# Message stage of a graph network on one core: GpSimd's four operations of a chunk released after the running sums instead of before them

### What does this kernel compute?

```python
msg_t = sum over r of einsum('ei,hio->eho', where(etype == r, h_t[src], 0), rel_weight[r])
msg_h = exp_map_zero(msg_t)                    # tanh of the norm, per edge and head
w = alpha * lam                                # alpha: softmax of the scores per destination
num = segment_sum(w[..., None] * msg_h, dst)   # 50000 edges into nodes
den = segment_sum(w, dst) + EPS
mid = project_to_ball(num / den[..., None])
agg_t = mean(log_map_zero(mid), axis=heads)
x = x + exp_map_zero(agg_t)
```

### What does the change do?

`mid` and `factor` are both signalled in one place (`hand_over`), after the last running sum of the turn. Pool's order becomes weigh, update, scatter. The half sum moves from the end of turn t to turn t+1, behind the sum of the squares of the raw messages and two `masked`; it goes to one of two buffers. ScalarE squares it at the start of its turn. The `masked` 3 to 7 of the next chunk move: 3 to 6 around the half sum, 7 into part B; none is left between `tanh_in` and `tanh`.

```diff
@@ pool
+                upd = upds[s]
-            with pool.Fori(1, NCH // 2 - 1) as i:
-                for s in range(2):
-                    update(i, s)
-                    weigh(i + s, 1 - s)
-                    scatter(i, s)
+            with pool.Fori(1, NCH // 2 - 1) as i:
+                for s in range(2):
+                    weigh(i + s, 1 - s)
+                    update(i, s)
+                    scatter(i, s)
@@ message_act, turn
+                if "C" in stages:
+                    act.wait_ge(sm["upd"], t - 1)
+                    nc.scalar.activation(updsq, upds[s], ACT.Square).then_inc(sm["updsq"], 1)
...
-                if "B" in stages:
-                    act.wait_ge(sm["upd"], t)
-                    nc.scalar.activation(updsq, upd, ACT.Square).then_inc(sm["updsq"], 1)
@@ message_dve, turn
                     m = done(V.tensor_reduce(ka[0], sqb.rearrange("p c (h o) -> p (c h) o", o=D), AX.X, ALU.add))
+                if ahead:
+                    masked(t + 1, 3)
+                    masked(t + 1, 4)
+                if Cc:
+                    dve.wait_ge(sm["weighed"], t - 1)
+                    if not (isinstance(t, int) and t < 4):
+                        dve.wait_ge(sm["o"], t - 3)
+                    V.tensor_tensor(upds[s], mine[:, :, 0:D], mine[:, :, D:2 * D], ALU.add).then_inc(sm["upd"], 1)
+                if ahead:
+                    masked(t + 1, 5)
+                    masked(t + 1, 6)
                 if Cc:
                     dve.wait_ge(sm["updsq"], t - 1)
...
                 if ahead:
-                    masked(t + 1, 4)
+                    masked(t + 1, 7)
...
-                    V.tensor_tensor(kc[1], kc[0], thC, ALU.mult).then_inc(sm["factor"], 1)
+                    if not (isinstance(t, int) and t < 3):
+                        dve.wait_ge(sm["rescaled"], t - 2)
+                    c1 = done(V.tensor_tensor(kc[1], kc[0], thC, ALU.mult))
...
+                def hand_over():
+                    if B:
+                        done.wait(b1)
+                        dve.sem_inc(sm["mid"], 1)
+                    if Cc:
+                        done.wait(c1)
+                        dve.sem_inc(sm["factor"], 1)
...
-                            if c == 0 and half == 1 and B:
-
-                                done.wait(done(ins))
-                                dve.sem_inc(sm["mid"], 1)
-                            elif c < n - 1 or half == 0:
+                            if c < n - 1 or half == 0:
                                 marks[half] = done(ins)
...
                     else:
                         ins.then_inc(sm["agg"], 1)
+                        dve.wait_ge(sm["agg"], t + 1)
+                if not last_chunk:
+                    hand_over()
                 if ahead == 2:
                     for c in range(3):
                         masked(t + 2, c)
...
-                if B:
-
-                    dve.wait_ge(sm["weighed"], t)
-                    V.tensor_tensor(upd, other[:, :, 0:D], other[:, :, D:2 * D], ALU.add).then_inc(sm["upd"], 1)
```

More of the change, by code:

```diff
@@ L177, in build @@
                 small[:].rearrange("p n c -> p (n c)")[:, 4 * SC:4 * SC + C * MW].rearrange("p (c f) -> p c f", f=MW)]
-        upd, updsq = lnc[:, 0, 0:C, :], lnc[:, 1, 0:C, :]
+        upds, updsq = [lnc[:, 0, C * v:C * v + C, :] for v in range(2)], lnc[:, 1, 0:C, :]
         scratch = score[:].rearrange("p c h -> p (c h)")
@@ L501, in attention_pool @@
             weigh(0, 0)
+            weigh(0, 1)
             update(0, 0)
-            weigh(0, 1)
             scatter(0, 0)
+            weigh(1, 0)
             update(0, 1)
-            weigh(1, 0)
             scatter(0, 1)
@@ L509, in attention_pool @@
                 for s in range(2):
+                    weigh(i + s, 1 - s)
                     update(i, s)
-                    weigh(i + s, 1 - s)
                     scatter(i, s)
+            weigh(NCH // 2 - 1, 1)
             update(NCH // 2 - 1, 0)
-            weigh(NCH // 2 - 1, 1)
             for s in range(2):
@@ L522, in attention_pool @@
             scatter(NCH // 2 - 1, 0)
+            weigh(NCH // 2, 0)
             update(NCH // 2 - 1, 1)
-            weigh(NCH // 2, 0)
             scatter(NCH // 2 - 1, 1)
@@ L891, in raw_out, with turn @@
                 nc.scalar.copy(rawsb[:, 2 * m:2 * m + 2, :], bk).then_inc(sm["rawsb"], 1)
-            def turn(s, t, stages="AB", ahead=2):
+            def turn(s, t, stages="AC", ahead=2):
+                if "C" in stages:
+                    act.wait_ge(sm["upd"], t - 1)
+                    nc.scalar.activation(updsq, upds[s], ACT.Square).then_inc(sm["updsq"], 1)
                 if ahead == 2:
@@ L947, in message_act @@
             turn(0, 0, stages="A")
-            turn(1, 1)
+            turn(1, 1, stages="A")
             with act.Fori(1, NCH // 2 - 1) as i:
@@ L954, in message_act @@
             turn(0, NCH - 1, ahead=0)
-            turn(1, NCH, stages="B", ahead=0)
-            turn(0, NCH + 1, stages="", ahead=0)
+            turn(1, NCH, stages="C", ahead=0)
+            turn(0, NCH + 1, stages="C", ahead=0)
         def message_dve(dve):
@@ L1014, in turn @@
                     b1 = done(V.scalar_tensor_tensor(heads(kb[0]), esum, EPS, wsum, ALU.mult, ALU.add))
-                if ahead:
-                    masked(t + 1, 3)
                 if B:
@@ L1024, in turn @@
                     b1 = done(V.reciprocal(kb[1], kb[0]))
-                if ahead:
-                    masked(t + 1, 5)
                 dve.wait_ge(sm["norms"], t + 1)
@@ L1053, in turn @@
                 ins.then_inc(sm["tanh_in"], 1)
-                if ahead:
-                    masked(t + 1, 6)
                 dve.wait_ge(sm["tanh_in"], t + 1)
@@ L1062, in turn @@
                     b2 = done(V.tensor_tensor(kb[5], kb[1], kb[3], ALU.mult))
-                if ahead:
-                    masked(t + 1, 7)
                 dve.wait_ge(sm["tanh"], t + 1)
@@ L1101, in turn @@
                     done.wait(b1)
[L1102 to L1106, removed]
+                    b1 = done(V.scalar_tensor_tensor(kb[6], kb[6], 0.5 / H, kb[4], ALU.mult, ALU.mult))
+                def hand_over():
[5 more added lines that the diff above has]
+                        dve.sem_inc(sm["factor"], 1)
                 if A:
@@ L1132, in turn @@
                         ins.then_inc(sm["chain_end"], 1)
+                        dve.wait_ge(sm["chain_end"], 1)
+                        hand_over()
                         dve.wait_ge(sm["carry"], 1)
```

### What did one profiled run look like?

The page is one execution under the profiler, slowest core; times in us unless marked ns, Lnnn a source line. Parts: engine busy times, 40 slices in busy tenths (PEclk is TensorE's granted clock), DMA queues, the critical chain, the costliest instruction groups (busy, mean ns, idle before and its releaser), DMA issues. The chain is left out here.

```text
span 5302.1 us, 58405 instructions
## 1 busy us (share of the span) xinstructions
PE 2992.7 (56%) x11497; PEld 2117.0 (40%) x11497; DVE 3502.1 (66%) x6048; ACT 2315.6 (44%) x4634; POOL 3448.2 (65%) x3348
## 2 busy tenths in 40 slices
PE   3766772002555556665555544444677777777772
PEld 2333431002444434443444434443455545555451
DVE  6777783004777733333555556666799999999996
ACT  2545552002444434443545544444355545545452
POOL 6777677777777757776777757775055555555555
PEclk9889896555555555555555555555788888888886
DMA  4777752001222222222333322221222222222221
GB/s 149 245 239 248 258 185 82 1 1 37 64 65 63 65 55 69 70 66 58 109 110 110 105 78 66 66 70 49 44 65 71 68 65 76 65 74 66 64 72 39
DMA packets 501237, 470.60 MB, mean 89 GB/s; under 512 B 374672, under 2 KB 380398, under 8 KB 494130
## 3 DMA queue, kind: packets, MB, share of 16 engines
q1 hardware_dynamic: 378246, 263.72, 17.1%
q0 software_dynamic: 87856, 76.92, 6.8%
q10 hardware_dynamic: 35100, 129.62, 6.4%
HBM read 225.97 MB, written 274.11 MB: 94 GB/s over the span
## 5 line engine op out<-in xcount | busy, mean ns | idle before, releaser
L1271 POOL DMA_INDIRECT rows<-table,idxr x1176 | 1249.6, 1063 | 462.9 <-issue 340.5
L841 PE MATMUL bank<-relw,xm 128*128 128x256 f32 x3136 | 891.0, 440 | 241.5 <-DVE xm L968 241.4
L841 PEld LDWEIGHTS bank<-relw,xm 128*128 128x128 f32 x3136 | 665.0, 220 | 431.8 <-issue 295.4
L1862 PE MATMUL bank<-ident,zbuf 128*128 128x128 f32 x588 | 163.9, 434 | 1057.4 <-DVE zbuf L1425 1057.4
L1401 DVE TENSOR_TENSOR_SCAN prod<-prod 128x576 f32<-128x576 f32 x147 | 199.1, 1355 | 607.1 <-ACT prod L1783 606.1
L1899 PEld LDWEIGHTS bank<-agghead,ident 128*128 128x128 f32 x2352 | 531.8, 330 | 163.1 <-issue 149.0
L1271 POOL DMA_INDIRECT rows<-nodes,idxr x392 | 457.3, 1167 | 153.7 <-issue 111.6
L1271 POOL DMA_INDIRECT rows<-x_in,idxr x392 | 448.9, 1145 | 157.9 <-issue 113.2
L1862 PEld LDWEIGHTS bank<-ident,zbuf 128*128 128x128 f32 x588 | 105.1, 217 | 1114.2 <-DVE zbuf L1425 1114.2
L1899 PE MATMUL bank<-agghead,ident 128*128 128x64 f32 x2352 | 511.4, 411 | 12.9 <-ACT agghead L1792 12.9
L468 POOL DMA_INDIRECT out<-outs,idxr x392 | 399.3, 1019 | 153.5 <-issue 113.6
(11 more groups left out here) (305 smaller groups left out, 6652.4 us busy)
## 6 DMA issues: line engine op xcount, KB each, us to landing
table<-outs ACTq DMA_DIRECT2D x144, 512.0 KB
table<-outs SPq DMA_DIRECT2D x147, 256.0 KB, 2.2
selfr<-table SPq DMA_DIRECT2D x147, 256.0 KB, 3.1
nodes<-x_in SPq DMA_DIRECT2D x25, 1062.5 KB, 7.1
msums<-xd SPq DMA_DIRECT2D x25, 1056.0 KB
msums<-small SPq DMA_DIRECT2D x24, 1056.0 KB
dots<-hsrc SPq DMA_DIRECT2D x98, 256.0 KB
out<-outs ACTq DMA_DIRECT2D x48, 512.0 KB
```

Of the source, the lines that this page charges most:

```text
L841: ins = nc.tensor.matmul(bank[4 + c // 2][:, 256 * (c % 2):256 * (c % 2) + 256], xm[:, c, q * P:(q + 1) * P], relw[:, q, :], start=(q == 0 ...
L1271: pool.indirect_dma_start(out=ring[:, s, c, 0:width], out_offset=None, in_=table_[:, :], in_offset=bass.IndirectOffsetOnAxis(ap=idxr[:, s, ...
L1862: ins = nc.tensor.transpose(bank_[:, q * P:(q + 1) * P], source(q), ident[:])
```

### How long did it take before?

| | before |
|---|---|
| time, median of 3 | 5303.53 us (5298.89 to 5307.24) |
| profiled execution, its span | 5302.1 us |
| busy over the span: PE / DVE / ACT / POOL | 56% / 66% / 44% / 65% |
| DVE busy in the message stage (last third of the slices) | nine tenths or more |
| one turn of the message stage (4405.3 to 4435.7 us, end of running sums to end of running sums) | 30.4 us |
| `masked` (L968), mean of one | 0.672 us |
| sum of squares, 2048 elements (L997, L1143), mean | 2.286 us |
| half sum (L1147), mean | 0.68 us |
| running sums (L1123), 3800 to 5200 us: two large groups | 336 of 719 ns and 322 of 736 ns |
| short two-operand operations L1082 and L1090, mean | 596 ns and 740 ns |
| short two-operand operation L1093, mean | 192 ns |
| `scaled` product (L1096), mean; in the turn shown | 2.786 us; 2.29 us |
| ScalarE's part from the squares to `norms`, in the turn shown | 4414.21 to 4416.04 us |

### Faster or slower?

The edit saved 2.5% of the run time.

The kernel takes 5168.97 us after the change (median of four, 5165.61 to 5177.4) against 5301.21 us before: the ratio is 0.975, with a 95% interval of 0.9736 to 0.9764. That is 132 us less, where about 228 (5303.5 - 5075) had been forecast: inside the stated range of 5035 to 5170 us, by 1 us.

What follows compares the result with a forecast made beforehand. The message stage was taken as bound by VectorE, partly held by Pool: 7.5 us a turn removed, less 1.2, 1 and 0.4 lost, net 4.9; over 47 turns 230 us, giving 5075 us, range 5035 to 5170.

Steps and rivals of the forecast that it cites:

- The main cause: VectorE's running sums don't finish while Pool's elementwise operations run; released after them, sixteen sums take 4.2 us, not 10.3.
- The other holds: VectorE operations behind the sums: L1082 and L1090 lose about 0.9 us a turn on average, L1096 about 0.5.
- The strongest way to a slower kernel: `masked` held by Pool too: turn grows 1 to 1.5 us, 5360 us; slower by over 0.2% had chance 0.07.
- the open point of the forecast: Whether Pool holds `masked`: expected not, but no `masked` stood beside a Pool operation in the trace before.
- What was given back: New losses per turn set against 7.5 us removed: half sum 1.2 us, ScalarE idle 1 us, late signals 0.4 us.
- The half sum would be held by 1.2 us: VectorE's half sum reads two SBUF operands and meets Pool's L481 or L485: about 1.2 us lost a turn.
- The forecast's list of what would stand beside Pool: Pool's 8.4 us lie beside three `masked`, two sums of squares and two more `masked`.
- the reciprocal: VectorE operation reading one operand; it kept its 0.35 us beside Pool's L485, and `masked` was expected to do likewise.
- the rule for it: Two-operand VectorE operations don't finish while Pool's elementwise operations run; the half sum reads two from SBUF.
- ScalarE's 1.8 us to `norms`: ScalarE's time from squares to `norms` has one `masked` beside it, not three: about 1 us more idle a turn.
- the lost cover that the forecast meant: One `masked` instead of three beside ScalarE's 1.8 us from squares to `norms`: about 1 us more idle.
- Waits on late signals: Waits on pairs signalled late cost a little, say 0.4 us a turn.

### Why the prediction had the direction right and the size too large

**The main cause stands.** The forecast was that VectorE's running sums are held up by Pool's elementwise operations, and that releasing Pool behind them wins. It does: in the trace the sums of a turn went from 10.3 us (from the first to the last of the sixteen) to 4.4 us, and with the release alone put back ahead of the sums the kernel took 5406.9 us against 5169.0, 238 us more. It was then 2% slower than before the change, since all four of Pool's operations stood beside the sums, not two of them. The other holds that the change was to remove went as well: from the short operations behind tanh 0.87 us and from the 2048-element product 0.53 us a turn (its mean went from 2.82 to 2.29 us). Together 7.3 us a turn; 7.5 had been forecast.

**`masked` is not held.** The strongest way to a slower kernel was that `masked`, the products that feed the matmuls, would be held too. It reads one operand from PSUM and one from SBUF, and beside Pool's 3.61 us multiplication three of them took 1.89 us together, as before the change (1.88); the mean of one was 681 ns, 672 before. That was the open point of the forecast, and the trace closed it.

**What was given back was mis-sized: 4.4 us a turn, where 2.6 had been forecast.** The turn fell by 2.92 us (30.05 to 27.13), not by 4.9, and the time of 5169 us lies inside the stated range by 1 us, by luck more than by the sum. The terms:

- *The half sum would be held by 1.2 us.* It wasn't (0.68 us, its own duration): it came after Pool had finished. A small operation ahead of it was held instead, the floor of 32 sums of squares, a TENSOR_SCALAR with one SBUF operand: 1.45 us on average instead of 0.18. The forecast's list of what would stand beside Pool left this operation out, and for operations with one operand it had only the reciprocal, which was not held, as a pattern. With the floor made by a TENSOR_REDUCE at the same place it took 0.22 us, and the kernel 5113.7 us, 55 us less. Then the half sum came earlier and was held in about half of the turns (0.88 us on average), so the rule for it was right. The size of the term, 1.2 us, was right by luck; the operation was another. The Trainium skill, page "SBUF — State Buffer", section "Who interferes with whom", names `copy`, `cast` and `tensor_scalar` as operations that can enter a 2-port mode and can then contend with GpSimd, operations with both inputs in SBUF as contending with GpSimd's reads, and `tensor_reduce` as never contending on trn2. By that rule the trace agrees on all three: a sum of 0.35 us lasted 3.60 us beside Pool's 3.62 us multiplication, the floor 1.45 us on average, and both long reductions kept their 2.28 us.
- *ScalarE's 1.8 us to `norms`, which VectorE waits for, would have one `masked` beside it instead of three: 1 us more idle.* It was 1.5 us more (1.61 against less than 0.1), and about half of it for another reason. With a second `masked` put there nothing changed (5172.8 us). ScalarE waits in order for the half sum and made its one-hot copies behind it, so that Ln, the first step to `norms`, started late; with the copies ahead of that wait the kernel took 5133.3 us, 36 us less, and the wait fell to 0.85 us. What is left of it is the lost cover that the forecast meant: with a second `masked` there as well, and the floor and the wait behind the sums mended, it was 0.25 us. The forecast had looked at what VectorE offers ahead of the wait and not at what stood in ScalarE's queue.
- *Waits on late signals: 0.4 us.* They were 0.8 us behind the last sum, where VectorE waits for it before it signals Pool, and 0.2 us more than before ahead of the first sum of squares, for ScalarE's squares (17.4 us in 45 turns, 8.1 in 45 before).
- The rest, some 0.6 us a turn, is spread over short operations and not tested. About 0.3 us of it is VectorE's small TENSOR_SCALAR operations behind `norms`, which now run beside Pool's indirect writes (below).

**The costs hid one another.** With the floor's hold, the `masked` and the wait behind the sums mended together the kernel took 5111.6 us, no better than with the floor alone; with ScalarE's order mended too, 5052.8 us, below the 5075 us that had been forecast. Taking out one hold brought VectorE earlier to the next: to the half sum beside Pool's last addition, to ScalarE's squares, to a late Ln. Two things that the forecast had not read, the floor held by Pool and the copies in ScalarE's queue, gave 55 and 36 us singly, about the 94 us between the forecast and the measured time; no run has just these two together, and the kernel at 5052.8 us has two `masked` moved besides, so it does not show that the forecast's sum was right.

**At the end of the stage** 12.8 us are lost (58.9 us behind the last sum before, 71.6 after), which the forecast had left out. Most of it is a queue again, that of SyncE (SP), which issues the loads and stores. The last running sums are stored (`msums`), a gather reads back a row of them (`headsum`), and the last chunk waits for that gather. The timeline before (first three lines) and after:

```profile
5234.51 8.74 DVE L1123 SCALAR_TENSOR_TENSOR xd<-xd,cont,prod 128x128 f32<-128x128 f32 x12 [0.15 <-DVE xd L1123]
5243.33 0.36 SPq L429 DMA_DIRECT2D msums<-xd  x1
5248.13 1.08 POOL L519 DMA_INDIRECT headsum<-msums,idx_head  x1 [7.17 <-DMA msums<-xd]
...
5089.81 3.28 DVE L1111 SCALAR_TENSOR_TENSOR xd<-xd,cont,prod 128x128 f32<-128x128 f32 x12
5100.70 1.26 POOL L465 TENSOR_TENSOR outs<-lnc,selfr 128x512 f32<-128x512 f32 x1 [0.18 <-POOL lnc L461]
5102.05 0.37 SPq L393 DMA_DIRECT2D selfr<-x1slot  x1
5102.52 0.52 SPq L408 DMA_DIRECT2D msums<-xd  x1
5108.35 1.08 POOL L499 DMA_INDIRECT headsum<-msums,idx_head  x1 [6.39 <-DMA msums<-xd]
```

In SyncE's queue the store stands behind a load of node rows (`selfr`) that waits for Pool's update (its last operation is L465). Pool now does that update behind the sums, so the store goes out 9.4 us behind the last sum instead of 0.1, and the gather starts 15.3 us behind it instead of 4.9. With the release alone put back the gather started 4.9 us behind the last sum again. The other 2.4 us lie behind the gather (54.0 us before, 56.4 after); they are there with the release put back as well (56.4), so they come with the rest of the change, and Pool's new order, in which the last weighing stands ahead of an update, is the likely part of it. Neither SyncE's nor Pool's order was changed by itself in a run.

### What carries over to other kernels?

Ask of each VectorE instruction beside a Pool operation what kind it is, not only how long: here operations with two SBUF inputs and a TENSOR_SCALAR that started while Pool's operation ran did not finish until it ended, however small they were, while a TENSOR_REDUCE, a RECIPROCAL and a product with one PSUM operand ran through. Put the kinds that run through beside Pool, and turn a small one that does not into one that does. Expect that what is freed runs into the next hold. When a producer is moved later in a turn, go through the queue of every engine that waits for it, SyncE's too: what stands behind that wait moves as well. Here that was ScalarE's one-hot copies in every turn and SyncE's store at the end, and more cover on VectorE was worth nothing until the copies were moved ahead.

### What did the runs show of the hardware that was not expected?

- A 32-element TENSOR_SCALAR maximum on VectorE took up to 2.06 us beside Pool's 2.35 us addition (3850 to 5050 us, 1.45 on average), and 0.18 us before the change, with none of Pool's four operations beside it; the same maximum as a TENSOR_REDUCE took 0.22 us beside the addition.
- Beside Pool's indirect DMA instructions VectorE's small TENSOR_SCALAR operations also lasted a little longer, and its TENSOR_TENSOR did not. The groups after the change, 3850 to 5050 us:

```profile
L1060 DVE TENSOR_SCALAR score<-score 128x32 f32<-128x32 f32 x44 | 13.1, 298 | 0.0
L1036 DVE TENSOR_SCALAR score<-score 128x32 f32<-128x32 f32 x44 | 12.4, 282 | 1.5
...
L1069 DVE TENSOR_TENSOR score<-score 128x32 f32<-128x32 f32 x44 | 8.5, 192 | 0.0
```

Before the change, where Pool issued no indirect write beside them, the same two took 172 and 181 ns (L1076 and L1050), and a 32-element TENSOR_TENSOR 192 ns then too (L1093). It depends on the moment: of the small TENSOR_SCALAR operations after the change, those that started about 0.6 us after the start of an indirect DMA instruction took 0.20 us longer than the shortest of their line (mean of 60) and ended 0.98 us after that start, while those that started in its first 0.35 us took their usual time.
